# GNN stack on eight cores: loads in halves, waits per graph, GAT and GCN products in plain fp32, tanh and x summed by GpSimd

## What was changed

The program is written anew with the same grouping in four groups of two.

- Loads: adj and x come in halves of four graphs each (adj in one run of memory on both sides) instead of a quarter and three quarters. The small vectors are loaded from ScalarE's queue.
- Six matmuls whose result nobody reads (`warm`) become ten. The order of all engines is new.
- The products of GAT (`wh`) and GCN (`agg`) are plain fp32 matmuls: no high and low parts of the weights or of the transposed x. So are `h` and `y` of group 0 alone (`PLAIN = (0,)`). The layer 3 products stay split.
- The means over W2 (`W2_sums`) are eight matmuls instead of two behind sums on VectorE and GpSimd. The gamma and beta products of ScalarE go away.
- No `drain`: where an engine reads what it has just written, it waits on a semaphore. Many waits are for one graph instead of two.
- Leaky relu is done by ScalarE's Prelu in the step that makes the score. ELU is min(exp(h), 1) with the constant taken up by the layer norm: no negated relu on ScalarE and no sum on GpSimd, two VectorE steps per graph instead. The sum of tanh and x stays on GpSimd.
- r's high part goes from ScalarE to VectorE, in halves. The layer 3 softmax works on columns: a transposed row of w on all partitions, its maximum, the exponential of a column, one matmul for its sum.
- The last group is stored graph by graph.

```diff
-    warm:0 warm:1 S_product:0 warm:2 warm:3 Dn_cols:0 warm:4 Dn_cols:1 D_rows:0 S_product:1 px:0 Dn_cols:2 warm:5
-    D_rows:1 D_rows:2 S_product:2 px:1 h:0 W2_sums h:1 wa_product px:2 Dn_cols:3 qk_product y:0 S_product:3 D_rows:3
...
+    warm:0 warm:1 warm:2 warm:3 warm:4 warm:5 warm:6 Dn_cols:0 S_product:0 warm:7 D_rows:0 warm:8 S_product:1 px:0
+    Dn_cols:1 warm:9 h:0 S_product:2 D_rows:1 Dn_cols:2 Dn_cols:3 px:1 W2_sums D_rows:2 ss:0 h:1 S_product:3 y:0 px:2
...
-            sp.dma_start(flat_adj[:, 0:G, 0:N], adj_t[:, 0:G, :]).then_inc(l_adj[0], 16)
-            sp.dma_start(flat_x[:, 0:G, :], x[:, 0:G, :]).then_inc(l_x[0], 16)
+            sp.dma_start(adj_run[:, 0:HALF * N], adj_flat[:, 0:HALF * N]).then_inc(l_adj[0], 16)
+            sp.dma_start(flat_x[:, 0:HALF, :], x[:, 0:HALF, :]).then_inc(l_x[0], 16)
             sp.dma_start(raw_w1[:], rows(w1_t)).then_inc(l_w1, 16)
-            sp.dma_start(flat_adj[:, G:NGRAPH, 0:N], adj_t[:, G:NGRAPH, :]).then_inc(l_adj[1], 16)
+            sp.dma_start(adj_run[:, HALF * N:NGRAPH * N], adj_flat[:, HALF * N:NGRAPH * N]).then_inc(l_adj[1], 16)
...
+            def plain_product(dst, left, right):
+                for k in range(KD):
+                    last = mm(dst, left(k), right(k), start=k == 0, stop=k == KD - 1)
+                return last
...
             def W2_sums():
-                pe.wait_ge(s_w2sum, 1)
-                mm(ps[:, PREP_BANKS[0], 0:D], mean_row[:], w2_sums[:], start=True, stop=True)
-                pe.wait_ge(s_betasum, 1)
-                mm(ps[:, PREP_BANKS[0], D:2 * D], ones[:, 0:N], beta_sums[:], start=True, stop=True).then_inc(s_w2mm, 1)
+                pe.wait_ge(l_w2, 16)
+                pe.wait_ge(s_gmean, 1)
+                for k in range(KH):
+                    mm(ps[:, PREP, 0:D], gamma_mean[:, k:k + 1].to_broadcast([N, N]), raw_w2[:, k, :],
+                       start=k == 0, stop=k == KH - 1)
+                pe.wait_ge(l_beta, 16)
+                for k in range(KH):
+                    last = mm(ps[:, PREP, D:2 * D], beta_sb[:, k:k + 1].to_broadcast([N, N]), raw_w2[:, k, :],
+                              start=k == 0, stop=k == KH - 1)
+                last.then_inc(s_w2mm, 1)
...
             def wh(g):
-                pe.wait_ge(s_ftlo[1], done(g))
-                pe.wait_ge(s_gatlo, 1)
-                for q in range(G):
-                    last = split_product(ps[:, 2 * g + q, 0:D + 2], lambda s, k: FT[s][:, g, k, q, :],
-                                         lambda w, k: WGAT[w][:, k, :])
-                last.then_inc(s_wh, 1)
+                pe.wait_ge(s_fthi[1], done(g))
+                pe.wait_ge(s_wa, 1)
+                pe.wait_ge(l_gat, 16)
+                for q in range(G):
+                    plain_product(ps[:, 2 * g + q, 0:D + 2], lambda k: FTP[:, g, k, q, :],
+                                  lambda k: raw_gat[:, k, :]).then_inc(s_wh, 1)
...
-            def wrow(g):
-                pe.wait_ge(s_wcol, done(g))
-                nc.tensor.transpose(ps[0:G, 2 * g + 1, 0:N], wcol[:, g, :], ident[:]).then_inc(s_wrow, 1)
-            def pcols(g):
-                pe.wait_ge(s_prow, done(g))
-                mm(ps[:, 2 * g + 1, N:N + G], prow[:, g, :], ident[0:G, 0:G], start=True, stop=True).then_inc(s_pps, 1)
+            def wrows(g):
+                pe.wait_ge(s_wcol, done(g, G))
+                for q in range(G):
+                    nc.tensor.transpose(rows_of(g, 1)[:, q, 0:N], wcol[:, g, q:q + 1].to_broadcast([N, N]), ident[:]
+                                        ).then_inc(s_wrow, 1)
+            def p_sum(g):
+                pe.wait_ge(s_ecol, done(g, G))
+                mm(ps[:, 2 * g + 1, N:N + G], ones[:, 0:N], ecol[:, g, :], start=True, stop=True).then_inc(s_psum, 1)
...
-            def norm_statistics(layer, g):
-                for q in range(G):
-                    T.bn_stats(bn6[:, layer, g, q, :], V[:, g, q, :])
-                dve.drain()
-                for q in range(G):
-                    last = T.bn_aggr(mv[:, layer, g, q, :], bn6[:, layer, g, q, :])
-                last.then_inc(s_stat[layer], 1)
+            def statistics(layer, g, ready, nth=None):
+                for q in range(G):
+                    dve.wait_ge(ready, each(g if nth is None else nth, q))
+                    T.bn_stats(bn6[:, layer, g, q, :], V[:, g, q, :]).then_inc(s_bn[layer], 1)
+                for q in range(G):
+                    dve.wait_ge(s_bn[layer], each(g, q))
+                    T.bn_aggr(mv[:, layer, g, q, :], bn6[:, layer, g, q, :]).then_inc(s_stat[layer], 1)
...
             def v1(g):
-                dve.wait_ge(s_hneg, done(g))
-                T.scalar_tensor_tensor(V[:, g, :, :], rows_of(g, 0), 0.0, X[:, g, :, :], ALU.max, ALU.add
-                                       ).then_inc(s_v1pos, 1)
+                for q in range(G):
+                    dve.wait_ge(s_v1pos, each(g, q))
+                    T.scalar_tensor_tensor(V[:, g, q, :], Y[:, g, q, :], 1.0, V[:, g, q, :], ALU.min, ALU.add
+                                           ).then_inc(s_v1, 1)
+                statistics(1, g, s_v1)
...
-            def v1_sum(g):
-                pool.wait_ge(s_v1pos, done(g))
-                pool.wait_ge(s_hexp, done(g))
-                P.tensor_tensor(V[:, g, :, :], V[:, g, :, :], Y[:, g, :, :], ALU.add).then_inc(s_v1, 1)
```

More of the change, by code:

```diff
@@ L14 @@
+    wrows:2 u:3 v:2 p_sum:2 wrows:3 v:3 p_sum:3
 """
 DVE_ORDER = """
[L16 to L23, removed]
+    const HT_of:0 B_inv:0 HT_of:1 loops B_inv:1 D_inv:0 PT_of:0 HT_of:2 HT_of:3 g_mean B_inv:2 W1_low D_inv:1 PT_of:1
@@ L76, in gnn_stack_kernel, with nth_split, batch_of, on_dve @@
     front, back = slice(0, KH // 2), slice(KH // 2, KH)
-    PREP_BANKS = (6, 7)
+    HALF = NGRAPH // 2
+    PREP, SPARE = 6, 7
+    WA = G * N + 8
+    PLAIN = (0,)
+    BATCHES = ((0, 1), (1, 2), (2, NG))
+    ON_DVE = (((0,),) * 4,) * 4
+    SUM_ON_POOL = (0, 1, 2, 3)
+    def nth_split(g):
+        return g + 1 - len([p for p in PLAIN if p <= g])
+    def batch_of(g):
+        return [n for n, (first, end) in enumerate(BATCHES) if first <= g < end][0]
+    def on_dve(layer, g):
+        return ON_DVE[layer][g]
+    def on_act(layer, g):
+        return tuple(q for q in range(G) if q not in ON_DVE[layer][g])
     ctx = ExitStack()
@@ L216, in gnn_stack_kernel @@
         s_ftlo = [sem(f"s_ftlo{i}") for i in range(LAYERS)]
+        s_bn = [sem(f"s_bn{i}") for i in range(LAYERS)]
         s_stat = [sem(f"s_stat{i}") for i in range(LAYERS)]
+        s_vare = [sem(f"s_vare{i}") for i in range(LAYERS)]
         s_rstd = [sem(f"s_rstd{i}") for i in range(LAYERS)]
+        s_nmean = [sem(f"s_nmean{i}") for i in range(LAYERS)]
         s_nmr = [sem(f"s_nmr{i}") for i in range(LAYERS)]
@@ L245, in done, with each, normalized @@
             return (g + 1) * per
+        def each(g, q):
+            return g * G + q + 1
         def loaded(pair, g):
-            return pair[min(g, 1)]
+            return pair[g * G // HALF]
+        def normalized(engine, layer, g, q):
+            if q in on_dve(layer, g):
+                before = sum(len(on_dve(layer, i)) for i in range(g))
+                engine.wait_ge(s_xn[layer], before + on_dve(layer, g).index(q) + 1)
+            else:
+                before = sum(len(on_act(layer, i)) for i in range(g))
+                engine.wait_ge(s_xna[layer], before + on_act(layer, g).index(q) + 1)
         @block.sync
@@ L276, in _ @@
-            sp.dma_start(raw_qk_t[:], rows(wqk_t)).then_inc(l_uv, 16)
-            sp.dma_start(raw_uv[:, :, D:2 * D], rows(wv)).then_inc(l_uv, 16)
-            for g in range(NG):
-                sp.wait_ge(s_xn[3], done(g))
-                sp.wait_ge(s_xna[3], done(g))
+            sp.dma_start(raw_uv[:, :, D:2 * D], rows(wv)).then_inc(l_wv, 16)
+            for g in range(NG - 1):
+                for q in range(G):
+                    normalized(sp, 3, g, q)
                 sp.dma_start(out[:, g * G:(g + 1) * G, :], X[:, g, :, :]).then_inc(s_stored, 16)
-            sp.wait_ge(s_stored, 16 * NG)
+            for q in range(G):
+                normalized(sp, 3, NG - 1, q)
+                sp.dma_start(out[:, (NG - 1) * G + q, :], X[:, NG - 1, q, :]).then_inc(s_stored, 16)
@@ L386, in y @@
             def y(g):
-                pe.wait_ge(s_w2lo, 1)
+                pe.wait_ge(s_ra, done(g))
+                pe.wait_ge(s_rb, done(g))
+                if g in PLAIN:
+                    pe.wait_ge(s_w2, 1)
+                else:
+                    pe.wait_ge(s_w2lo, 1)
                 for k in range(KH):
-                    if k == front.start:
-                        pe.wait_ge(s_rlo_front, done(g))
-                    if k == back.start:
-                        pe.wait_ge(s_rlo_back, done(g))
+                    if g not in PLAIN and k == front.start:
+                        pe.wait_ge(s_rlo_a, nth_split(g))
+                    if g not in PLAIN and k == back.start:
```

(93 more changed lines are left out.)

597 lines of the change are left out of this document (289 added, 308 removed).

## The program it belongs to

```python
# x [64,128,256], adj [64,128,128]; all fp32; per graph:
def hypergraph_conv(x, adj, W, b):            # used twice: W1 (256->512), W2 (512->256)
    H = (adj != 0); w = adj[0, :]             # first row of adj as hyperedge weights
    Dn = 1 / (H @ w) ; Be = 1 / H.sum(0)
    return Dn * (H @ (Be * (H.T @ (x @ W.T)))) + b
h  = layer_norm(relu(hypergraph_conv(x, adj, W1, b1)), gamma, beta)
x  = LN(x + hypergraph_conv(h, adj, W2, b2) + x)                       # layer 0
Wh = x @ W_gat;  e = leaky_relu(Wh @ a1 + (Wh @ a2).T)
att = softmax(where(adj > 0.5, e, -9e15), axis=1)                      # over the first index
x  = LN(x + elu(att @ Wh))                                             # layer 1 (GAT)
A  = max(adj != 0, I); norm = deg^-1/2 * A * deg^-1/2
x  = LN(x + tanh(norm @ (x @ W_gcn) + b))                              # layer 2 (GCN)
w  = ((x @ Wq) * (adj @ (x @ Wk * mask))).sum(-1) * mask / 16
x  = LN(x + softmax(w, axis=nodes) * (x @ Wv))                         # layer 3
```

## Where the time went without the edit

| what | before |
| --- | --- |
| time, 3 runs | median 119.71 us (119.16 to 119.88) |
| span of the profiled execution | 117.1 us (slowest core; the cores 114.5 to 117.1) |
| TensorE (PE) busy | 93.7 us, 80%, 636 matmul instructions |
| VectorE (DVE) busy | 73.6 us, 63% |
| ScalarE (ACT) busy | 70.1 us, 60% |
| GpSimd (POOL) busy | 71.6 us, 61% |
| granted TensorE clock, mean of a core | 0.947 to 0.975 |
| chain that ended last | PE 45%, issue 13%, DVE 10%, POOL 9%, DMA 7%, ACT 7% |

### One profiled run, no edit

One profiled execution on the slowest core, in us unless ns is written; L12 is line 12 of the kernel. 1 busy time (PEld: TensorE's weight loads), 2 busy tenths in 40 slices (PEclk: granted clock), 3 DMA queues, 4 the chain that ended last, 5 costly groups with the idle time before them and its releaser, 6 DMA issues.

```text
span 117.1 us, 2072 instructions; the slowest of 8 cores (114.5 to 117.1 us)
## 1 busy us (share of the span) xinstructions
PE 93.7 (80%) x636; PEld 84.7 (72%) x636; DVE 73.6 (63%) x255; ACT 70.1 (60%) x167; POOL 71.6 (61%) x120
## 2 busy tenths in 40 slices
PE   5393899999999999999974958739989989997000
PEld 4281698999999999979844837539888979786000
DVE  1202769673334728849488356888899899988810
ACT  4011289799761996499699279995947533513320
POOL 2200487979999789877869944488884534440530
PEclk9999999999999999999999599999999999999965
DMA  2899899300000000000000000000000000000731
GB/s 55 88 252 260 178 250 330 125 0 0 0 0 6 0 3 3 0 0 6 0 0 0 0 0 0 3 0 0 6 0 0 0 0 6 0 0 0 176 123 65
DMA packets 5499, 5.65 MB, mean 48 GB/s; under 512 B 1136, under 2 KB 4464, under 8 KB 5488
## 3 DMA queue, kind: packets, MB, share of 16 engines
q1 hardware_dynamic: 5488, 5.52, 19.2%
HBM read 4.47 MB, written 1.05 MB: 47 GB/s over the span
## 4 chain that ended last, share of the span: by engine, by line
PE 45%; issue 13%; DVE 10%; POOL 9%; DMA 7%; ACT 7%; POOLq 3%; DVEq 2%; SPq 1%
PE ps L297 14%; PE ps L396 10%; DMA adjT<-in_adj_t 7%; POOL rstd L1025 4%; PE ps L370 4%; PE ps L419 3%; PE ps L410 2%; DVE FT_lo L600 2%; PE ps L450 2%; POOL VY L999 2%; PE ps L460 2%; PE ps L353 2%; PE ps L330 2%; ACT FT_hi L795 1%; ACT X L914 1%
## 5 line engine op out<-in xcount | busy, mean ns | idle before, releaser
L914 ACT ACTIVATE X<-VY,nmr,rstd 128x256 f32<-128x256 f32 x16 | 9.5, 597 | 8.6 <-POOL nmr L1028 8.6
L795 ACT ACTIVATE FT_hi<-ps 128x512 fp32r<-128x512 f32 x16 | 9.5, 593 | 8.0 <-PE ps L419 5.1
L624 DVE BATCH_NORM_STATS2 bn<-VY 128x6 f32<-128x256 f32 x32 | 12.0, 417 | 3.5 <-POOL VY L994 2.4
L600 DVE TENSOR_TENSOR FT_lo<-ps,FT_hi 128x512 fp32r<-128x512 f32 x16 | 10.9, 680 | 3.6 <-ACT FT_hi L795 3.4
L1025 POOL TENSOR_TENSOR rstd<-vare,neg_half 128x2 f32<-128x2 f32 x16 | 11.2, 702 | 2.3
L1023 POOL TENSOR_TENSOR vare<-mv,eps 128x2 f32<-128x2 f32 x16 | 3.6, 226 | 14.4 <-DVE mv L627 14.3
L396 PE MATMUL ps<-w_hi,r_hi 128*128 128x258 f32 x32 | 9.7, 302 | 0.0
L297 PE MATMUL ps<-wuv_hi,FT_hi 128*128 128x256 f32 x32 | 9.5, 297 | 0.0
L297 PE MATMUL ps<-FT_hi,w_hi 128*128 128x256 f32 x32 | 9.4, 294 | 0.0
L396 PE MATMUL ps<-w_lo,r_hi 128*128 128x258 f32 x32 | 9.0, 282 | 0.0
L396 PE MATMUL ps<-w_hi,r_lo 128*128 128x258 f32 x32 | 9.0, 282 | 0.0
(11 more groups left out here) (148 smaller groups left out, 336.1 us busy)
## 6 DMA issues: line engine op xcount, KB each, us to landing
raw_w<-in_w_t SPq DMA_DIRECT2D x2, 512.0 KB, 6.4
out_x<-X SPq DMA_DIRECT2D x4, 256.0 KB, 3.4
X<-in_x SPq DMA_DIRECT2D x1, 768.0 KB, 9.5
raw_qk_t<-in_wqk_t SPq DMA_DIRECT2D x1, 512.0 KB, 7.1
adjT<-in_adj_t SPq DMA_DIRECT2D x1, 384.0 KB, 8.8
X<-in_x SPq DMA_DIRECT2D x1, 256.0 KB, 7.1
raw_gat_t<-in_gat_w_t SPq DMA_DIRECT2D x1, 256.0 KB, 7.5
raw_gat<-in_gat_w SPq DMA_DIRECT2D x1, 256.0 KB, 7.6
```

Of the source, the lines that this page charges most:

```text
L600: T.tensor_tensor(FT[1][:, g, :, :, :], chunks_of(g, bank), FT[0][:, g, :, :, :].bitcast(fp32), ALU.subtract).then_inc(s_ftlo[layer], 1)
L624: T.bn_stats(bn6[:, layer, g, q, :], V[:, g, q, :])
L795: A(FT[0][:, g, :, :, :], chunks_of(g, bank), ACT.Copy).then_inc(s_fthi[layer], 1)
L914: A(X[:, g, G - 1, :], V[:, g, G - 1, :], ACT.Identity, scale=rstd[:, layer, g, G - 1:G], bias=nmr[:, layer, g, G - 1:G]).then_inc(s_xna[l ...
```

## Timing with the edit

The edit saved 3.3% of the run time.

The changed kernel took 116.19 us (median of four, 114.52 to 118.0) against 119.44 us before: ratio 0.967, 95% interval 0.958 to 0.976.

A forecast was written before the change was run, and what follows sets the result against it. The prediction took TensorE to bound the kernel, nearly full from 13.76 us on. About 12 us given back, mostly waiting, against about 7 us of added TensorE work gave 115.0 us, range 110.5 to 119.0.

The forecast's parts named there:

- TensorE gets about 7 us more work, and pays it: On TensorE: 48 plain products 4 us, six more W2-means products 2.6 us, wider layer 3 transposes near 0.5 us.
- Waits in GAT and behind it, 6 us: Between 54 and 74 us and behind: 4 us from TensorE idling and waits; 2 us from VectorE's lighter late stage.
- The tail, 1 us: At the kernel's end: the last store cut in two and the shorter softmax chain give 1 us.
- The head, 5 us off: At the start: half of adj in the first load lets group 0's px and h begin earlier, 5 us less.
- the strongest way to a slower kernel: Head bound by x and W1 gives 1 us, GAT's waits only change name; about 122 us. No chance of its own.

## Afterwards

### Why the prediction came out near, and which step missed

It said 115.0 us in a range of 110.5 to 119.0 us, from 12 us given back against 7 us of added TensorE work; 116.19 us were measured, against 119.44 us before. The main cause of the gain is the joint work of two parts, each of which undoes it when put back: the plain fp32 product of GAT, which takes away waits of TensorE, and the loads in halves, without which the head is longer than before. With GAT's product put back as a split product (on a version with the adj diagonal loaded first, which took 115.98 us) the kernel took 120.5 us. With the loads of that version put back to a quarter and three quarters it took 118.8 to 119.1 us. With nothing but the loads in halves and the diagonal first the old kernel did not gain: ratio 1.012.

To judge the steps, each core's span is cut at the first relu of group 0 (all before it is the head), at the first matmul of the last product of layer 0 (`py`) and at VectorE's last sum of layer 3 (`v3`; all behind it is the tail). All lengths are of one execution before and one after.

- **TensorE gets about 7 us more work, and pays it.** Right where it can be read. The eight matmuls for the means of W2 took 1.73 + 1.73 us against 0.87 before, the predicted 2.6 us; a plain product took 0.44 us (sixteen instructions, two for each product, in 3.53 us). The stretch from the first relu to the first `py`, where TensorE was already full, grew from 16.5 to 20.7 us (21.1 on one core): 4.2 us. The terms that can lie there (2.6 us for W2 and up to 1.3 us for the plain h and y of group 0) give 3.9; the new order also moved steps into this stretch and out of it, which the prediction did not count. The other 3.1 us (GAT, GCN, the transposes of layer 3) lie where waits went away at the same time, and no run shows them alone. Four more unused warm matmuls were not counted either; most of the ten stand where TensorE would wait for loads.
- **Waits in GAT and behind it, 6 us.** Right in size. From the first `py` to the last `v3` it took 67.0 to 67.2 us instead of 69.8 to 71.5: 2.7 to 4.4 us less, so with the estimated 3.1 us of added matmul work 5.8 to 7.5 us went away. TensorE's busy time between 54 and 74 us rose from 15.4 to 19.8 us of 20 on the slowest core. About 1.5 us of it the prediction had not named: on the three cores that took 71.3 to 71.5 us the granted clock had fallen to half for a while in that stretch (mean 0.83 to 0.85 from 64 to 74 us), on the five with 69.8 to 69.9 it had not, and after the change it does so on none. What the shorter ELU and the dropped drains gave by themselves was not measured.
- **The tail, 1 us.** Too small: 2.1 us on most cores (8.0 to 5.9). Storing the last group in one piece again gave back only 0.5 us.
- **The head, 5 us off.** This is the step that missed. It was 3.8 to 6.6 us shorter on five cores, but only 1.3 and 0.2 us shorter on two and 0.2 us longer on the slowest, and the slowest core sets the time. I had priced the head by when adj would be there, and not by the other loads, nor by the spread over eight cores, nor by the clock. The change starts eight small loads on a second queue at the same moment as adj, x and W1. What I had named as the strongest way to a slower kernel came true in part: the head stayed bound by loads on some cores, though by adj and its diagonal rather than by x and W1; once the diagonal was loaded first, W1 was the late one (TensorE waited 2.3 us for it on the slowest core).

So the near hit is in part luck. On the slowest core of each execution the head gave 5.2 us less than predicted, and the tail and the stretch from `py` to `v3` gave 1.1 and about 1.5 us more, the latter by a clock that the prediction did not speak of.

Why the head spreads is settled as to where the loads stand. With the adj diagonal first and the seven other small loads behind the large ones (and ScalarE's one step that needs the node mask moved back) all cores had their first relu at 13.0 to 14.7 us and the kernel took 111.29 us, ratio 0.934. With only the two broadcast bias rows moved behind x and the diagonal first it took 112.34 us; with only the diagonal moved 115.98 us, no clear gain over 116.19. So the two rows of 1 KB each, copied to 128 partitions at the start, cost 3.6 us, more than the whole measured gain of 3.3 us. The Trainium skill's "DMA: Bandwidth & Descriptors", section "Queues, rings and completion order", says that each DMA engine takes turns between the queues that have work for it, packet by packet. By that rule short packets on a second queue delay large loads of the first; the heads agree, but no run tells it from the cost of reading one row 128 times.

A late core can lose twice. On the slowest core of the changed kernel the granted clock was at half (1.2 GHz) from about 9.3 us, behind a wait of 1.3 us for adj; its diagonal landed 3.95 us later than the quickest core's, and the six steps behind it took 5.78 instead of 3.06 us. 4.0 us of lateness became 6.7 us of head. The clock fell in the head on four of the eight cores, and those are the four with the latest heads (17.6 to 21.3 us against 14.6 to 15.7). Half clock in the head was there before the change too: the first product that reads x (eight matmuls) took 1.66 to 1.71 us on all eight cores, as on the slowest core after, and 0.89 us on the three earliest cores after. How much of the mean head is the half clock stays open: nine unused matmuls put into the waits gave 117.04 us, and they cost 3.9 us of TensorE themselves.

### What to carry to other kernels

Where eight cores run without waiting for each other, cut each core's span at a few common starting times before explaining a change: here two of four legs were equal to half a us, and most of the spread sat in the first. Small vectors are not free because they are small: issue what the first matmuls need alone and first, keep broadcast rows behind it, and then check each engine's list for the first step that reads a load now late (a 4 KB mask made ScalarE wait 2.0 to 7.4 us in that way). Plain fp32 can be the better product where its operand must otherwise be split by an engine that TensorE waits for: 0.08 us more for each of GAT's 16 products, against 4.5 us in this order of steps.

### What I had not expected of the hardware

- Loads of 2 to 4 KB took 7 to 13 us to land when issued beside the large ones (only the first of them 3.2 to 8.6): the diagonal 7.5 us on one core and 11.4 us on another in the same execution, and 1.6 to 2.3 us, by core, when it was the first load of all.
- The first load of adj landed 2.4 to 3.1 us after its issue in the kernel before, with 128 KB, and after 3.0 to 8.4 us in the changed kernel, with 256 KB and small loads on a second queue. With the same 256 KB and no second queue at the start it was 3.0 to 5.5 us.
- TensorE's granted clock fell to 0.50 at about 9.3 us on the slowest core, behind seven warm matmuls and a wait of 1.3 us, and stood there until 19.5 us, though TensorE was full again from 13.6 us on.
- A duration can show half clock where the record of the clock does not: before the change the same eight matmuls took 1.66 to 1.71 us on all eight cores, and the record shows 0.50 in that stretch on three of them.
